# Zero rows issued by SyncE, and statistics, slots and inversions in other places, in a two-layer transformer kernel

### Which function is being tuned?

```python
x = x + tanh(g_xattn[0]) * xattn0(layernorm(x), ctx, mask)   # 16 heads of 8
x = x + tanh(g_ffn[0])   * ffn0(layernorm(x))                # shared + 2 of 8 experts, 512 wide
x = x + tanh(g_xattn[1]) * xattn1(layernorm(x), ctx, lens)   # 16 heads of 64, causal and padded
x = x + tanh(g_ffn[1])   * ffn1(layernorm(x))                # shared + 4 of 16 experts, 176 wide

def attention(q, k, v):          # of one head
    return softmax(where(allowed, q @ k.T * scale, -big)) @ v
def ffn0(h):                     # top 2 of 8, weights renormalized
    y = silu(h @ w1_shared) @ w2_shared
    for e in range(8):
        y = y + cw[:, e] * (silu(h @ w1[e]) @ w2[e])
```

### What was edited?

- The four transfers of zeros are issued by SyncE, behind its load of the context of group 1, instead of by ScalarE.
- Statistics of groups 1 and 2 have buffers of their own and are computed at steps 27 and 40 of the last group of attention 0; those of group 3 after group 1's rows are normalized.
- The slot numbers and the tile table of group 0 are computed at steps 46 and 47 instead of 41 and 43.
- GpSimd scatters the rows of groups 1 to 3 before it splits the weights of attention 1, and waits for the last stored tile before the first gather of group 1 instead of at the end of the feed-forward.
- VectorE inverts the sums of two items with one instruction; GpSimd normalizes one step later.
- In attention 1 ScalarE copies 24 of the 32 transposed items of a group instead of 16.

```diff
--- before.py
+++ after.py
@@ -75,8 +75,8 @@
 ROWS0 = (6144, 16384)
 XRING, YRING = 6, 4
 TURN_B_SLOT, ADD0_SLOT, LN_SLOT = 5, 30, 38
-CLEAR_STEP = 8
-ROUTE0_LOGITS, ROUTE0_SHIFT, ROUTE0_EXP, ROUTE0_PARTS, ROUTE0_PLACES, ROUTE0_SLOTS = 29, 31, 33, [35, 36, 37], 39, [41, 43]
+STATS_STEPS = [27, 40]
+ROUTE0_LOGITS, ROUTE0_SHIFT, ROUTE0_EXP, ROUTE0_PARTS, ROUTE0_PLACES, ROUTE0_SLOTS = 29, 31, 33, [35, 36, 37], 39, [46, 47]
 GATHER_STEPS = {(0, 2 + 2 * j): 8 + j for j in range(8)} | {(0, 24 + 3 * j): 16 + j for j in range(8)} \
     | {(1, 24 + 3 * j): 24 + j for j in range(8)}
 ADD_STEPS = {(0, 18): 1, (0, 48): 2, (1, 48): 3}
@@ -272,6 +272,8 @@
     share = sb("share", [P, GROUPS * TILES, K0])
     tile_row, tile_expert = (sb(n, [P, sum(SETTILES0)], I32) for n in ("tile_row", "tile_expert"))
     zeros = sb("zeros", [P, 2 * D])
+    mean_more = sb("mean_more", [P, GROUPS - 1, TILES, 2])
+    rstd_more, vareps_more = sb("rstd_more", [P, GROUPS - 1, TILES]), sb("vareps_more", [P, GROUPS - 1, TILES])
     ntile, first_tile, ends = (sb(n, [P, E0]) for n in ("ntile", "first_tile", "ends"))
     square = sb("square", [P, E0, E0])
     tile_e, tile_x, tile_r = (sb(n, [P, max(SETTILES0)]) for n in ("tile_e", "tile_x", "tile_r"))
@@ -406,6 +408,15 @@
         return phase_sems[-1]
 
     PHASES = ("attn0", "ffn0", "attn1", "ffn1")
+    def moments_of(s, n):
+        return mean_more[:, n - 1, :, :] if s is sems["ffn0"] and n else meanvar[:, :, :]
+
+    def vareps_of(s, n):
+        return vareps_more[:, n - 1, :] if s is sems["ffn0"] and n else vareps[:, :]
+
+    def rstd_of(s, n):
+        return rstd_more[:, n - 1, :] if s is sems["ffn0"] and n else rstd[:, :]
+
     def rows_of(s, n):
         return xn_more[:, n - 1, :, :] if s is sems["ffn0"] and n else xn[:, :, :]
 
@@ -464,7 +475,7 @@
         p=p1, pt=pt1, ctx=ctx1, wo=wo1, bo=bo1, gate=gate[:, 1:2],
 
         units=[(w, j, 28 + (3 * j + i) * 25 // (3 * PAIRS - 1)) for j in range(PAIRS) for i, w in enumerate("qkv")],
-        act_parts={"q": 1, "k": 0, "v": 1}, dve_parts={"q": 0, "k": 1, "v": 0}, turned_by_act=range(1, ITEMS, 2),
+        act_parts={"q": 1, "k": 0, "v": 1}, dve_parts={"q": 0, "k": 1, "v": 0}, turned_by_act=[n for n in range(ITEMS) if n % 4],
         pbuf=PBUF1, invert=4, lag=7, wo_step=41)
 
     def units_at(att, it, step, ahead):
@@ -538,7 +549,14 @@
             sp.dma_start(dst, a[name]).then_inc(w_ffn0_in, 16)
         for dst, name in ((bq1[:, :], "bq1"), (bk1[:, :], "bk1"), (bv1[:, :], "bv1")):
             sp.dma_start(dst, a[name]).then_inc(bias1_in, 16)
-        for it in range(1, GROUPS):
+        load_ctx(att0, 1, len(att0.units))
+        sp.wait_ge(cleared, 4)
+        for i, n in enumerate(ROWS0):
+            for rows in (rows_in[i], rows_out[i]):
+                sp.dma_start(rows.rearrange("(p r w) d -> p r (w d)", p=P, w=2),
+                             zeros[:, :].unsqueeze(1).to_broadcast([P, n // (2 * P), 2 * D]))\
+                  .then_inc(sems["ffn0"].cleared, 16)
+        for it in range(2, GROUPS):
             load_ctx(att0, it, len(att0.units))
         for dst, name in ((wo1[:, :, :], "wo1"),
                           (wr1[:, :], "wr1")):
@@ -604,16 +622,21 @@
 
         def ln(s, n):
             pool.wait_ge(s.ln_var, FIRST + n + 1)
-            pool.tensor_tensor(rstd[:, :], vareps[:, :], minus_half[:, :], ALU.pow).then_inc(s.ln_rstd, 1)
+            pool.tensor_tensor(rstd_of(s, n), vareps_of(s, n), minus_half[:, :], ALU.pow).then_inc(s.ln_rstd, 1)
+
+        def stored_to(s, n):
+
+            for j in range(n - YRING, n):
+                pool.wait_ge(s.y_stored[j % YRING], 16 * (j // YRING + 1))
 
         def attention(att, nxt):
             s = att.s
 
             def step_of(it, step, items, ahead):
-                n = step - att.invert
+                n = step - att.invert - 1
                 if 0 <= n < items:
 
-                    pool.wait_ge(s.inverted, FIRST + it * ITEMS + n + 1)
+                    pool.wait_ge(s.inverted, FIRST + (it * ITEMS + n) // 2 + 1)
                     buf, slot = n % att.pbuf, n % ITEMS
                     parts = [(0, 2, SEQ)] if att is att0 else [(0, 1, P), (1, 1, SEQ)]
                     for qt, tiles, wd in parts:
@@ -624,6 +647,8 @@
                     ins.then_inc(s.normed, 1)
                 if step == LN_STATS:
                     ln(*ahead)
+                if ahead is not None and ahead[0] is sems["ffn0"] and step in STATS_STEPS:
+                    ln(ahead[0], STATS_STEPS.index(step) + 1)
                 stack(it, step, ahead)
                 if att is att1 and ahead is not None and ahead[0] is s:
                     if step == CTX_STEP:
@@ -696,16 +721,13 @@
         def gather(n):
 
             g, rest = divmod(n, TILES * K0)
+            if g == 1 and rest == 0:
+                stored_to(sems["ffn0"], NTILES0)
             if g >= 2 and rest == 0:
                 pool.wait_ge(sems["ffn0"].added, g - 1)
             pool.indirect_dma_start(
                 gathered[:, g % 2, rest, :], None, rows_out[int(g > 0)],
                 bass.IndirectOffsetOnAxis(ap=slot_i[:, n:n + 1], axis=0)).then_inc(sems["ffn0"].gathered[g], 16)
-
-        def stored_to(s, n):
-
-            for j in range(n - YRING, n):
-                pool.wait_ge(s.y_stored[j % YRING], 16 * (j // YRING + 1))
 
         def ffn0(nxt):
             s = sems["ffn0"]
@@ -720,22 +742,18 @@
                     pool.wait_ge(s.slots, 1)
                     for n in range(TILES * K0):
                         scatter(n)
-                        if n == 3:
-                            ln(s, 1)
-            ln(s, 2)
-            ln(s, 3)
+                    ln(s, 3)
+            pool.wait_ge(s.slots, 2)
+            for n in range(TILES * K0, GROUPS * TILES * K0):
+                scatter(n)
             pool.wait_ge(w_attn1_in, 16 * 4)
             for i in range(3):
                 split(att1.s, i, [(wqkv1[:, i, :], wqkv1_split[:, i, 0, :], wqkv1_split[:, i, 1, :])])
-            pool.wait_ge(s.slots, 2)
-            for n in range(TILES * K0, GROUPS * TILES * K0):
-                scatter(n)
             pool.wait_ge(att1.s.w_split, 3)
             stored_to(s, SETTILES0[0])
             for n in range(TILES * K0):
                 gather(n)
             ln(nxt, 0)
-            stored_to(s, NTILES0)
 
         def ffn1(nxt):
             pool.wait_ge(w_ffn1_in, 48)
@@ -1253,17 +1271,7 @@
                 act.activation(att.pt[:, n % PTBUF, 0:att.width], bank[TURN_BANK + n % 2][:, 0:att.width], ACT.Copy)\
                    .then_inc(s.turned_act, 1)
 
-            def clear_rows():
-                act.wait_ge(cleared, 4)
-                for i, n in enumerate(ROWS0):
-                    for rows in (rows_in[i], rows_out[i]):
-                        act.dma_start(rows.rearrange("(p r w) d -> p r (w d)", p=P, w=2),
-                                      zeros[:, :].unsqueeze(1).to_broadcast([P, n // (2 * P), 2 * D]))\
-                           .then_inc(sems["ffn0"].cleared, 16)
-
             def step_of(it, step, items, ahead):
-                if att is att0 and it == 0 and step == CLEAR_STEP:
-                    clear_rows()
                 if 0 <= step - att.lag < items:
                     turned_out(it, step - att.lag)
                 if step == LN_OUT:
@@ -1417,9 +1425,9 @@
             chain.link(ins)
             dve.memset(spare[:, 0:1], 0.0)
             for t in range(TILES):
-                ins = dve.bn_aggr(meanvar[:, t, :], stats[:, t, :])
+                ins = dve.bn_aggr(moments_of(s, n)[:, t, :], stats[:, t, :])
             chain.link(ins)
-            dve.tensor_scalar(vareps[:, :], meanvar[:, :, 1], EPS, None, ALU.add).then_inc(s.ln_var, 1)
+            dve.tensor_scalar(vareps_of(s, n), moments_of(s, n)[:, :, 1], EPS, None, ALU.add).then_inc(s.ln_var, 1)
 
         def ln_apply(s, grp, n, last, part=0, parts=1):
 
@@ -1427,7 +1435,8 @@
             if last is not None:
                 dve.wait_ge(last[0].ln_turned, FIRST + last[1] + 1)
             for t in range(part * TILES // parts, (part + 1) * TILES // parts):
-                dve.tensor_scalar(rows_of(s, n)[:, t, :], resid[:, grp * TILES + t, :], meanvar[:, t, 0:1], rstd[:, t:t + 1],
+                dve.tensor_scalar(rows_of(s, n)[:, t, :], resid[:, grp * TILES + t, :],
+                                  moments_of(s, n)[:, t, 0:1], rstd_of(s, n)[:, t:t + 1],
                                   ALU.subtract, ALU.mult).then_inc(s.ln_xn, 1)
 
         def split_x(s, n):
@@ -1541,17 +1550,18 @@
                 for m in units:
                     project_out(m, group, bank[PROJ_BANKS[m % 2]], used_by(att, it, m) if ahead is not None else None)
 
-            def invert(it, n):
+            def invert_pair(it, n):
 
                 slot, group = n % ITEMS, it + n // ITEMS
-                dve.wait_ge(s.exped, FIRST + it * 2 * ITEMS + 2 * (n + 1))
```

(26 more changed lines are left out.)

### What does the profiler show before the change?

One profiled execution on the slowest core, in us unless ns is written; L12 is line 12 of the kernel. 1 busy time (PEld: TensorE's weight loads), 2 busy tenths in 40 slices (PEclk: granted clock), 3 DMA queues, 4 the chain that ended last, 5 costly groups with the idle time before them and its releaser, 6 DMA issues.

```text
span 1097.3 us, 21212 instructions
## 1 busy us (share of the span) xinstructions
PE 914.9 (83%) x6648; PEld 710.3 (65%) x6648; DVE 746.8 (68%) x2735; ACT 538.7 (49%) x1576; POOL 444.1 (40%) x572
## 2 busy tenths in 40 slices
PE   4338888888678888978799898699788999999997
PEld 1224656565466778956576576476577888778886
DVE  2338888788776335448977968767775866858665
ACT  4358888786333334447566566465612223232221
POOL 3437878686471720037753754544715000000000
PEclk9668999897898999989899899899989999999999
DMA  7894001000020221100000002200000000000000
GB/s 261 305 386 176 11 1 33 1 2 1 10 92 28 90 63 54 48 12 26 8 11 13 10 12 95 112 1 2 2 1 1 1 11 1 1 10 1 11 1 10
DMA packets 47933, 52.57 MB, mean 48 GB/s; under 512 B 5072, under 2 KB 44496, under 8 KB 47056
## 3 DMA queue, kind: packets, MB, share of 16 engines
q1 hardware_dynamic: 23184, 23.95, 6.6%
q10 hardware_dynamic: 22592, 23.07, 5.9%
q0 software_dynamic: 2048, 4.20, 1.3%
HBM read 21.97 MB, written 29.23 MB: 47 GB/s over the span
## 4 chain that ended last, share of the span: by engine, by line
PE 61%; DVE 23%; issue 6%; ACT 3%; ACTq 3%; DMA 2%; POOL 1%; SPq 1%; DVEq 0%; POOLq 0%
PE bank L899 7%; PE bank L885 7%; PE bank L771 6%; PE bank L772 5%; PE bank L773 5%; PE bank L1139 5%; DVE p L1562 4%; PE bank L966 3%; PE bank L916 3%; PE bank L1144 3%; PE bank L1046 3%; ACTq L1260 3%; PE bank L838 3%; PE bank L924 2%; PE bank L1036 2%
## 5 line engine op out<-in xcount | busy, mean ns | idle before, releaser
L623 POOL TENSOR_TENSOR p<-p,rden 128x512 f32<-128x512 f32 (+2 forms) x384 | 256.6, 691 | 191.1 <-DVE rden L1554 190.3
L1243 ACT ACTIVATE p<-p,nmax 128x256 f32<-128x256 f32 (+1 forms) x512 | 241.0, 477 | 109.5 <-DVE nmax L1562 76.9
L1562 DVE CUSTOM_DVE_ANT_0 p<-bank,mask 128x256 f32<-128x256 f32 (+1 forms) x512 | 174.6, 379 | 4.6 <-issue 4.6
L899 PE MATMUL bank<-ident,p 128*128 128x128 f32 x896 | 150.5, 299 | 10.2 <-issue 5.3
L1377 ACT ACTIVATE silu<-bank 128x512 f32<-128x512 f32 x108 | 64.3, 599 | 182.6 <-PE bank L773 182.4
L899 PEld LDWEIGHTS bank<-ident,p 128*128 128x128 f32 x896 | 110.2, 151 | 44.3 <-issue 23.4
L1573 DVE COPY pt<-bank 128x512 f32<-128x512 f32 (+1 forms) x152 | 95.8, 631 | 10.8 <-PE bank L899 10.6
L1800 DVE SCALAR_TENSOR_TENSOR acc<-bank,combine,acc 128x128 f32<-128x128 f32 x256 | 72.1, 344 | 44.8 <-PE bank L1144 41.4
L607 POOL TENSOR_TENSOR rstd<-vareps,minus_half 128x4 f32<-128x4 f32 x16 | 16.5, 1028 | 210.8 <-DVE vareps L1422 210.7
L1243 ACT ACTIVATION_READ_ACCUMULATOR p<-p,nmax 128x1 f32 x512 | 99.7, 195 | 0.0
L771 PE MATMUL bank<-x_high,wup_split 128*128 128x512 f32 x216 | 90.8, 420 | 9.7 <-DVE hidden L1892 8.6
(11 more groups left out here) (243 smaller groups left out, 1881.6 us busy)
## 6 DMA issues: line engine op xcount, KB each, us to landing
rows_in<-zeros ACTq DMA_DIRECT2D x1, 8192.0 KB, 34.1
rows_out<-zeros ACTq DMA_DIRECT2D x1, 8192.0 KB, 48.8
w<-in_w SPq DMA_DIRECT2D x2, 2304.0 KB, 13.7
rows_in<-zeros ACTq DMA_DIRECT2D x1, 3072.0 KB, 10.0
rows_out<-zeros ACTq DMA_DIRECT2D x1, 3072.0 KB, 17.6
x_tile<-rows_in SPq DMA_DIRECT2D x46, 64.0 KB, 1.8
rows_out<-y_tile SPq DMA_DIRECT2D x46, 64.0 KB, 1.6
ctxT<-in_ctxT SPq DMA_DIRECT2D x8, 256.0 KB, 3.4
```

The source lines that it names most:

```text
L623: ins = pool.tensor_tensor(pn, pn, inv, ALU.mult)
L899: ins = pe.transpose(out[:, col:col + P], att.p[:, n % att.pbuf, lo + kt * P:lo + (kt + 1) * P], ident[:, :])
L1243: act.activation(pn, pn, ACT.Exp, bias=nmax[:, n % ITEMS, qt:qt + 1], scale=-1.0, accum_out=den[:, n % ITEMS, qt:qt + 1]).then_inc(s.exped, 1)
L1562: ins = dve.tensor_tensor_reduce(att.p[:, n % att.pbuf, lo:lo + wd], src[:, lo:lo + wd], mask, -1.0, -2 * NEG, ALU.add, ALU.min, accum_out ...
```

### What were the times without the change?

| What | Before |
|---|---|
| median of 3 runs | 1102.02 us (1099.6 to 1106.58) |
| profiled execution, its own time | 1099.06 us |
| its span | 1097.3 us |
| TensorE matmul busy | 914.9 us (83%) |
| VectorE busy | 746.8 us (68%) |
| ScalarE busy | 538.7 us (49%) |
| GpSimd busy | 444.1 us (40%) |

### What did the forecast say?

It took ScalarE's stall behind the zeros as the largest loss, and TensorE, 87% busy, as the limit in the attentions. Terms 31 + 9 + 3 - 3 + 6 + 14 = 60 gave 1042 us, range 1024 to 1062.

### What happened to the run time?

Run time went down by 5.1%.

The kernel after takes 1046.95 us (median of 4 runs, 1041.22 to 1052.91), beside 1103.9 us for the kernel before (4 runs, 1099.6 to 1106.58). The ratio is 0.9488, 95% interval 0.9422 to 0.9554. The profiled executions have spans of 1039.4 us and 1097.3 us.

A forecast was written before the change was run, and what follows sets the result against it.

The forecast's parts named there:

- The stall: Early in attention 0: with the zeros issued by SyncE, ScalarE's stall of 32.5 us should vanish, minus 31 us.
- Between the attentions: Attention 0 to expert tiles: earlier statistics and the moved weight split shorten normalization; TensorE's work limits the gain to 9 us.
- The slot table behind the last context copy: End of attention 0: the slot table overlaps the output projection (3.80 us), minus 3 us.
- What the moved split gives back: Expert tiles: GpSimd's weight split now runs beside them and gives back about 3 us.
- the start of attention 1: Context halves no longer wait for the last row store at 469.03, minus 6 us.
- Both attentions: Halved reciprocals, fewer additions and moved copies cut some 57 us of VectorE; with TensorE 87% busy, counted as 14 us.
- Later context loads: SyncE delivers contexts of groups 1 and 2 late, later normalization starves transposes: about 1115 us; chance of slower 0.02.

### Why was the prediction right, and where its steps were off?

**The main cause.** The kernel became 5% faster mainly because ScalarE no longer issues the zeros. With that edit alone on the kernel before, the time fell from 1100.56 to 1070.64 us: 29.9 us. The whole change brought 57.0 us, measured from 1103.9, the median of fewer runs of the kernel before, to 1046.95. The second largest part is VectorE's inversion of two items at a time: without it the kernel took 1063.28 us. While the zeros were issued from ScalarE, it started no exponential from 35.9 to 68.4 us, and the other engines ran dry behind it. SyncE is held about as long, 36.6 us for the four issues (34.3 on ScalarE), and nobody waits for it. The Trainium skill (DMA: Bandwidth & Descriptors, Issuing engines are not separate DMA queues) says that all issuing engines feed the same 16 DMA engines, and that issuing from several only saves time on the sequencer, usually little beside the transfer. The trace agrees with the first part (378 GB/s before and 384 after the move, from 34 to 70 us). The second differs here: the issues took over half of the some 62 us in which the zeros were written, and on ScalarE they were on the path.

**The stall (predicted 31 us).** The prediction counted the stall of ScalarE behind the zeros as path almost whole. Right in mechanism and size: 29.9 of 32.5 us. The rest fits the work that the other engines did meanwhile (TensorE 7.4 us); that it is this was not shown by a run. In the profile of the kernel after the first output comes only 26.5 us earlier; kernels with the same code in that part differ by up to 3.8 us there, so that profile alone would have given the wrong size.

**Between the attentions (predicted 9 us).** Statistics computed earlier and a weight split moved away were to shorten the normalization of the rows until TensorE itself set the pace. It was 7.0 us, and the reason given for the limit holds: TensorE is busy 24.3 of the 32 us that remain. The normalizations took 1.1 to 2.9 us, where one had been drawn out to 6.93 us beside GpSimd's split of attention 1's weights, which is gone from there; the 2.9 us lie beside another split of weights (277.4 to 282.4 us). This is read from traces; no run undid that part alone.

**The slot table behind the last context copy (predicted 3 us).** It was to run beside TensorE's output projection. From the start of the last product with the values (285.4 us before, 258.4 after) to the output addition it was 11.2 us and is 10.1. TensorE's output projection is now hidden, as foreseen, but slots and table, one after the other on VectorE from 259.2 to 268.5 us, have become the path in its place. What the prediction left out is that they start later: at 283.3 us before, 2.1 us ahead of that last product, and now 0.8 us behind it. So 2.9 us of the hidden 3.8 are given back. Their length hardly changed (9.1 and 9.4 us), and in both kernels a part of it is drawn out beside GpSimd's split of the feed-forward's weights, in the kernel before the table (first row of each pair), in the kernel after the slots (second row):

```profile
285.65 0.96 DVE L1768 TENSOR_TENSOR square<-before,ntile 128x64 f32<-128x64 f32 x1
283.61 0.18 DVE L1744 SCALAR_TENSOR_TENSOR above<-rank,combine_ahead 128x32 f32<-128x32 f32 x1
```

```profile
265.66 0.23 DVE L1780 TENSOR_TENSOR square<-before,ntile 128x64 f32<-128x64 f32 x1
259.52 1.31 DVE L1756 SCALAR_TENSOR_TENSOR above<-rank,combine_ahead 128x32 f32<-128x32 f32 x1
```

The split ran from 285.3 to 291.5 us before and from 258.3 to 264.5 after: the same two operations took 0.96 and 0.18 us, and then 0.23 and 1.31. All of attention 0 behind the first output is 1.6 us shorter, within the scatter of the profiles.

**What the moved split gives back (predicted 3 us), and the start of attention 1 (predicted 6 us).** GpSimd's split of attention 1's weights was to slow the expert tiles beside which it now runs; and the halves of the context were no longer to wait for the last row store. The size of the give-back was right, the cause was not. The tiles of groups 1 to 3 take 3.3 us more. But the split ran from 347.8 to 358.2 us, mostly beside the end of group 0's tiles and the shared expert, and these took 53.5 us where they had taken 54.1: no loss. The longer pieces are farther on. The normalization for attention 1 took 4.74 us where it had taken 1.1, in just the time in which GpSimd made the halves of the context, which the removed wait lets it do early; and the chain follows a tile load for 2.40 us at 411.8, for which TensorE itself stood idle 0.44 us, beside one such load that both kernels have (3.26 us in the chain, 3.49 before). How much each is worth wasn't separated by a run. What the halves gave at the other end is 7.3 us, from 10.0 to 2.7 between the last tile product's start and the first scores.

**Both attentions (predicted 14 us).** This is the step that failed, though its sum was near, and that is luck. It counted VectorE's saved time over both attentions and capped it by TensorE's 87%. Attention 0 gained nothing: from its first output on it took 163.3 and 163.9 us with single inversions, and 162.6 and 164.4 with pairs. TensorE was busy 88.2 of 101 us in its middle before and 88.6 of 102 after, and its chain there is mostly TensorE's. All 17.8 us came in attention 1, and they went back when ScalarE again made 16 of the 32 copies and VectorE again inverted single items (338.5 us, where the kernel before has 340.3). Of VectorE's two reliefs there the pairs count: with single inversions back the kernel took 1063.28 us, with the 16 copies back 1042.89 us beside 1046.95 for the kernel after. Of the 17.8 us, 11.9 are the pairs' at an unchanged clock (338.5 to 326.6 us with 16 copies, clock 0.95 in both); the rest comes with a granted clock of 0.96 instead of 0.95 beside the moved copies, and how much is the copies' and how much the clock's stays open. The copies took 17.7 us of VectorE's busy time away (32 of 553 ns), put 11.5 us on ScalarE (195.9 to 207.4 us busy in attention 1), and bought nothing that the times show. The pairs took away 35 us: an addition and a reciprocal averaged 289 and 166 ns for one item, and average 187 and 178 ns for two. A likely reason that the pairs are worth more: the addition stands directly between the wait for the next scores and the masking that frees their bank, whereas a copy stands behind the masking. No run moved an addition behind it, so this is argued, and ScalarE's extra work is a rival for the copies. The chain fits it: in the middle of attention 1 VectorE had 5.0% of it in the additions and 10.7% in the masking; in the kernel after TensorE's scores, value products and transposes lead it, and both are down to some 2% together.

**Later context loads (the way to a slower kernel).** SyncE, held by the zeros, might have delivered contexts late, and the later normalization starved the transposes. It didn't come: SyncE was free at 69.5 us and had 30 us to spare for group 2, and attention 1 with the later normalization and nothing else that bears on it took 338.5 us, beside 339.4 without it.

So the terms of 31, 9, 3, 3 (given back), 6 and 14 were 29.9, 7.0, 1.6, 3.3, 7.3 and 17.8 us (the first from the run with that edit alone, the others from single profiles); the total of 60 was 57.0 us. Overestimates of 4.8 us in all (the larger give-back among them) and underestimates of 5.1 cancelled, which is luck too. The measured terms add up to 60.3 and not to 57.0, as they come from different profiles; by the stretches of one pair of profiles, with 26.5 us in the first place, the sum is 57.9, the difference of the spans.

### What carries over to other kernels?

Look at which engine issues a large transfer, and at the length of the issue itself in the queue's rows. If it is a compute engine and the issue lasts longer than its slack, move the issue to an engine that has nothing due. Then don't count a relief of an in-order engine by busy time alone, but look at what stands behind the removed instruction: here small ones ahead of the operation that frees a buffer for the bounding engine were worth more than larger ones behind it, though no run shows that the place is the reason. Look too at what a moved piece of work lands beside, and at when it can start: one slot operation on VectorE took 1.31 us instead of 0.18 beside a split on GpSimd, and slots and table, moved to hide 3.8 us, started 2.9 us later. And take the noise of a stretch from kernels that run the same code in it before reading a difference of two profiles.

### What did the hardware show?

- The four issues of zeros, two of 3072 KB and two of 8192 KB in packets of about 1 KB, took 0.65, 5.84, 7.69 and 22.37 us of SyncE's queue, and 0.63, 4.91, 7.90 and 20.85 of ScalarE's. The last was issued at about the pace of the DMA engines: 8192 KB in 22.37 us are 375 GB/s, and the engines moved 381 in all from 34 to 70 us. The ones ahead of it were issued faster than that (8192 KB in 7.69 us).
- VectorE's addition of two values per partition took 0.15 us where GpSimd did no multiplication, and 0.61 us where it lasted until GpSimd's multiplication ended (516.83 and 516.81 us). The Trainium skill (SBUF — State Buffer, Who interferes with whom) states that a VectorE instruction with two inputs in SBUF contends with a GpSimd instruction that reads SBUF, and calls the ports that they share an exclusive lock. The trace agrees with it: the addition's inputs are both in SBUF, and its end falls 20 ns behind GpSimd's; so do the ends of three more additions of 0.61 or 0.62 us between 507 and 530 us, within 30 ns.
- TensorE's granted clock from 34 to 70 us was 0.51 in the kernel before, close to the lower of its two levels (1.2 GHz), where TensorE was busy 7.4 us; it was 0.78 with the zeros moved alone and 0.66 in the kernel after, with 27.8 and 28.8 us busy. The kernel with 0.66 had its first output 2.7 us later than the one with 0.78. The clock alone does not explain this: the kernel with single inversions and 16 copies had 0.72 and its first output 0.2 us behind that of the kernel with 0.78, and the one with 24 copies had 0.69 and was 4.0 us behind.
- Over attention 1 the same matmuls kept TensorE busy 296.0 us at a granted clock of 0.93 (single inversions, 24 copies), 290.3 at 0.95 (pairs, 16 copies) and 288.1 at 0.96 (the kernel after). Differences of some us between two kernels can be this.
